# Two halves of an attention output projection placed side by side on TensorE

## The diff under test

On TensorE both halves of the projection of the item before now stand ahead of the first unit. On ScalarE the first chunk of unit a comes after the normalisation of the first half of the queries. On VectorE the scales of the output weights and the addition of the second half come ahead of the chunks of unit a. Item 0 keeps its order.

```diff
@@ TensorE, item(i)
                 a, b, c = units_of(i)
-                if i:
-                    out_project(i - 1, 0)
+                for t in range(HALVES):
+                    if i:
+                        out_project(i - 1, t)
                 if a is not None:
                     unit(a, i)
                 if i == 0:
                     value_transposes(0)
-                if i:
-                    out_project(i - 1, 1)
                 if b is not None:
                     unit(b, i)
                 p_transposes(i)
@@ ScalarE, item(i)
                 exps(i, 1, range(REP))
-                if a is not None:
+                if i == 0:
                     first_chunk(a)
-                if i == 0:
                     values_hi(0)
                 normalise(i, 0, range(REP))
+                if i and a is not None:
+                    first_chunk(a)
                 normalise(i, 1, range(0, 2))
                 if not last:
                     scored_hi(i + 1)
@@ VectorE, item(i)
                 inverse(i, 1)
+                for kind, g, k in ready_in(i):
+                    dequant(kind, g, k)
+                if i:
+                    accumulate(i - 1, 1)
                 if a is not None:
                     chunks(a)
                 if i == 0:
                     values_lo(0)
                     for h in range(RAWS, REP):
                         dequant("o", 0, h)
-                for kind, g, k in ready_in(i):
-                    dequant(kind, g, k)
-                if i:
-                    accumulate(i - 1, 1)
```

## The program it belongs to

```python
x = x + 0.5 * _L0_ffn_ref(_layernorm(x, axis=-1), L0_ffn_base_W, ...)      # 28 experts, top 2, LoRA rank 8
x = x + _L0_attn_ref(_layernorm(x, axis=-1), L0_attn_q_codes, ...)
x = x + 0.5 * _L0_ffn_ref(_layernorm(x, axis=-1), L0_ffn_base_W, ...)

def _L0_attn_ref(hidden_states, ...):          # hidden_states (8, 256, 512), NH 32, NKV 8, HD 128
    q = hidden_states @ _dequant(q_codes, q_scales)
    k = hidden_states @ _dequant(k_codes, k_scales)
    v = hidden_states @ _dequant(v_codes, v_scales)
    ...
    q = _rope(q)
    k = _rope(k)
    ...
    scores = jnp.einsum('bhqd,bhkd->bhqk', q, k) * scale + mask[None, None]
    attn = jax.nn.softmax(scores, axis=-1)
    out = jnp.einsum('bhqk,bhkd->bhqd', attn, v)
    out = out.transpose(0, 2, 1, 3).reshape(b, s, NH * HD)
    return out @ _dequant(o_codes, o_scales)
```

## The kernel as it stood

| what | value |
|---|---|
| median of 3 runs | 1352.71 us (1352.32 to 1352.81) |
| profiled execution, its own time | 1352.32 us |
| its span in the trace | 1350.5 us |
| TensorE matmul busy | 1307.4 us (97%) |
| VectorE busy | 1118.9 us (83%) |
| ScalarE busy | 918.8 us (68%) |
| GpSimd busy | 803.3 us (59%) |
| granted TensorE clock | 0.992 of full speed |

### Its profile

One profiled execution on the slowest core, in us unless ns is written; L12 is line 12 of the kernel. 1 busy time (PEld: TensorE's weight loads), 2 busy tenths in 40 slices (PEclk: granted clock), 3 DMA queues, 4 the chain that ended last, 5 costly groups with the idle time before them and its releaser, 6 DMA issues.

```text
span 1350.5 us, 21489 instructions
## 1 busy us (share of the span) xinstructions
PE 1307.4 (97%) x7040; PEld 1112.4 (82%) x7040; DVE 1118.9 (83%) x2038; ACT 918.8 (68%) x2464; POOL 803.3 (59%) x652
## 2 busy tenths in 40 slices
PE   6989799999999999999999999999999999998998
PEld 5867578888888888888888888888888888887887
DVE  6667789888988898889888988898889888885664
ACT  4555467777777777777777777777777777776441
POOL 0013287776777677767776777677767776870000
PEclk9999889999999999999999999999999999999999
DMA  7011122322232223222222232223222222210011
GB/s 241 16 32 48 31 57 70 80 63 54 71 79 63 56 70 79 63 56 71 79 63 56 71 79 63 56 71 79 63 56 71 79 63 56 71 48 0 32 48 47
DMA packets 49582, 86.05 MB, mean 64 GB/s; under 512 B 7616, under 2 KB 8512, under 8 KB 49472
## 3 DMA queue, kind: packets, MB, share of 16 engines
q1 hardware_dynamic: 49472, 84.68, 23.3%
HBM read 38.52 MB, written 4.19 MB: 32 GB/s over the span
## 4 chain that ended last, share of the span: by engine, by line
PE 90%; DVE 6%; ACT 2%; issue 1%; DMA 0%; SPq 0%; DVEq 0%; ACTq 0%
PE ps L408 18%; PE ps L409 17%; PE ps L410 17%; PE ps L519 13%; PE ps L520 12%; PE ps L544 4%; PE ps L567 4%; PE ps L560 2%; DVE bn L844 1%; PE ps L528 1%; DVE qT L992 1%; PE ps L414 1%; PE ps L463 1%; DVE x L952 1%; DMA x<-x_in 0%
## 5 line engine op out<-in xcount | busy, mean ns | idle before, releaser
L992 DVE SCALAR_TENSOR_TENSOR qT<-ps,qks,qT 128x512 f32<-128x512 f32 x384 | 287.2, 748 | 48.2 <-ACT qT L733 20.1
L519 PE MATMUL ps<-xT_hi,codes 128*128 128x512 f32 x768 | 309.9, 403 | 10.0 <-ACT kT L733 3.1
L520 PE MATMUL ps<-xT_lo,codes 128*128 128x512 f32 x768 | 302.5, 394 | 0.0
L740 ACT ACTIVATE probs<-ps,nmax 128x128 f32<-128x128 f32 (+1 forms) x512 | 209.3, 425 | 117.0 <-DVE nmax L1019 117.0
L1138 POOL TENSOR_TENSOR qT<-qT,cosq 128x512 f32<-128x512 f32 x128 | 165.7, 1295 | 111.6 <-DMA swap<-qT 70.2
L408 PE MATMUL ps<-w_hi,oT_hi 128*128 128x512 f32 (+1 forms) x544 | 215.9, 397 | 2.8 <-DVE oT_lo L878 2.8
L409 PE MATMUL ps<-w_hi,oT_lo 128*128 128x512 f32 (+1 forms) x544 | 212.4, 390 | 0.0
L410 PE MATMUL ps<-w_lo,oT_hi 128*128 128x512 f32 (+1 forms) x544 | 212.1, 390 | 0.0
L648 ACT ACTIVATE oT_hi<-ps 128x512 fp32r<-128x512 f32 (+1 forms) x144 | 86.2, 598 | 165.7 <-PE ps L410 128.1
L750 ACT ACTIVATE probs<-probs,rinv 128x128 f32<-128x128 f32 (+1 forms) x512 | 191.4, 467 | 0.0
L519 PEld LDWEIGHTS ps<-xT_hi,codes 128*128 128x128 f32 x768 | 145.8, 190 | 44.2 <-issue 6.7
(11 more groups left out here) (107 smaller groups left out, 2922.3 us busy)
## 6 DMA issues: line engine op xcount, KB each, us to landing
swap<-qT SPq DMA_DIRECT2D x256, 128.0 KB, 2.3
raw<-qkv_codes SPq DMA_DIRECT2D x48, 256.0 KB, 3.4
swap<-kT SPq DMA_DIRECT2D x64, 128.0 KB, 2.3
raw<-o_codes SPq DMA_DIRECT2D x32, 256.0 KB, 2.9
scl<-o_scales SPq DMA_DIRECT2D x32, 256.0 KB, 3.3
out<-x SPq DMA_DIRECT2D x8, 512.0 KB, 2.8
x<-x_in SPq DMA_DIRECT2D x1, 2560.0 KB, 13.6
qT<-f_weights SPq DMA_DIRECT2D x8, 256.0 KB, 6.0
```

The lines of the kernel that those rows point to most:

```text
L519: pe.matmul(to, codes[:, u, c, :], xT_hi[:, duo, c, :], start=True, stop=False, skip_group_check=True)
L520: pe.matmul(to, codes[:, u, c, :], xT_lo[:, duo, c, :], start=False, stop=True, skip_group_check=True).then_inc(p_done, 1)
L740: mm = act.activation(probs[:, at:at + w], s_ps[:, at:at + w], ACT.Exp, bias=nmax[:, t, h:h + 1], accum_out=rsum[:, t, h:h + 1])
L992: dve.scalar_tensor_tensor(out=to, in0=bank_of((n, c)), scalar=scale_of(n, c), in1=to, op0=ALU.mult, op1=ALU.add).then_inc(ev_done, 1)
```

## Forecast, written ahead of the run

The prediction took TensorE to bound the kernel where the change acts. Losses of about 0.55 us per even and 1.0 us per odd item make about 50 us over 32 pairs, giving 1400 us, range 1373 to 1422.

## On the chip

The edit cost 3.6% of the run time.

The changed kernel takes 1400.98 us (median, 1400.04 to 1402.31) where the kernel before takes 1352.51 us on the same chip: 1.036 times as long, with a 95% interval of 1.0343 to 1.0378. That is 48.5 us slower.

A forecast was written before the change was run, and what follows sets the result against it.

The forecast's parts named there:

- TensorE bounds the kernel and has nothing to win: On TensorE, over nearly all items: it waited only 2.5 us for other engines, so hardly anything can be won.
- A wait for the low part of the second half's input: At the projection's second half on TensorE: waiting for oT_lo loses under 0.1 us in even items, about 0.5 us in odd.
- About 0.5 us more before the transposes of the probabilities: After the two units on TensorE: the first unit starts 2.73 us later, so the transposes lose about 0.5 us.
- three waits at the same height: Before the transposes: VectorE's chunks, ScalarE's chain and a bank wait fall in the same half microsecond, in parallel.
- a bank wait of unit b's third chunk: In the second unit on TensorE: its third chunk waits for a bank, inside the same half microsecond.
- ScalarE's chain: On ScalarE: it releases the second row of transposes at about 719.65, which started at 719.19 before; the same 0.5 us.
- the transposes' own wait: At the first transposes: they reuse the third chunk's bank, which VectorE ends at 719.0; about 0.5 us lost.
- The sum: Over the items: an even one loses about 0.55 us, an odd one about 1.0, and 32 pairs about 50 us.
- the move of the addition of the second half: On VectorE: adding the second half earlier gives nothing back, since nothing on TensorE waited for it.
- The way to the other side: Waits overlap with slack the timeline doesn't show, TensorE stays fed, time stays at 1353 us; chance of same 0.04.

## Afterwards

### Why the prediction was right

The forecast was 1400 us and slower; measured were 1400.98 us against 1352.51 before. The main cause: the second half of the output projection, moved ahead of the item's first unit, starts that unit (unit a) 2.7 us later, with VectorE's and ScalarE's work on that unit, and on the probabilities behind it, due at the same time as before. TensorE waits. Shown by removal: with the changed order kept and those waits cut (low part of the projection's input earlier, evictions of unit a at 256 of 512 columns, two of four normalisations of the second rows left out) the kernel took 1353.95 us, against 1352.04 for the kernel before beside it.

- TensorE bounds the kernel and has nothing to win. It holds: TensorE's share of the chain that ended last was 90% before, and the best of the runs in the new order only came back to the old time. The forecast took TensorE's waits before the change as 2.5 us, which are those before matmuls alone; weight loads waited another 8.2 us in the same 980 us, which changes nothing here.
- A wait for the low part of the second half's input: forecast 0.5 us in odd items and under 0.1 in even ones. In the odd items the first weight load of the second half waited up to 0.6 us for VectorE's low part, and the units start 0.48 us late against the pace of the kernel before; in the even items 0.03 us. With that low part written first, the interval that ends in an odd item fell by 0.47 us, and the kernel took 1389.91 us.
- About 0.5 us more before the transposes of the probabilities, in all items. It measured 0.51 us in both: the eight matmuls of the second unit, from the first start to the last, take 2.09 us where they took 1.59 us. The forecast counted three waits at the same height, VectorE's evictions, ScalarE's normalisations and a bank wait of unit b's third chunk, and not their sum. That was the step that decided the size. Shortening ScalarE's chain alone, by two normalisations moved ahead of the first unit's first chunk, gave nothing (1400.64 us). Shortening VectorE's evictions of the first unit alone, to 256 of 512 columns, gave 12.7 us (1388.24 us), and 20.2 us of waits for ScalarE came up where 45.2 us of bank waits had stood. With both shortened, and the low part first, the even item was back at 17.10 us against 17.08.
- Which of the three is first was not as told. The forecast put the transposes' own wait in front, for the bank that the first unit's last chunk leaves. In the trace the second unit's second and third chunk wait first, for the banks of the first unit's second and third (0.25 and 0.56 us of idle weight load), and the transposes follow at the old pace. The forecast named the third chunk alone. The evictions behind both waits are the same, but that the bank waits also come to half a microsecond is in part luck.
- ScalarE's chain was put at the same half microsecond. It ended about 0.2 us before its transposes needed it. (The parts that the forecast lists for it add up to 3.80 us where it used 3.86, which changes nothing.)
- The sum: 0.55 and 1.0 us forecast, 0.53 and 1.00 us measured, times 32 pairs. The forecast's own terms give 49.6 us and so 1402 us, rounded to 1400; that it lies within 1 us of the measured time is luck, as single items differ from their like by up to 2 us.
- The forecast priced the move of the addition of the second half at nothing, and did not say what it is worth that ScalarE's first chunk moves. With TensorE's order changed alone the kernel took 1478.01 us, so the moves on ScalarE and VectorE together carry 77 us in the new order; how much of it is either one's was not measured. With ScalarE's move the normalisations of the first rows start 11.7 us after the last transposes, and without the moves 15.9 us after them, behind the first unit's first chunk.
- The way to the other side, slack that the timeline doesn't show, did not occur: the items are longer, by 0.53 or 1.00 us (medians).

My expectations after the result were weaker than the forecast. The low part first, two normalisations moved ahead of unit a and its evictions halved were together to bring back everything and brought 29 us (1371.65 us), because the first two of these edits meet on ScalarE in odd items, where the first unit's first chunk comes 0.6 us later than with the low part alone moved; a run with one normalisation left out instead of two moved reached 1364.97 us and showed a third wait behind the two, the one before the value products, on the same ScalarE chain through unit b's first chunk and VectorE's low parts. Only with 0.45 us more cut from that chain did the time return, to within 1.9 us. The same cuts were not made in the kernel before, where TensorE waits so little that they could hardly gain much.

The profile's busy share would have hidden all this. TensorE's matmuls are busy 97% of the span before and 96% after, but in the same 980 us (250 to 1230) they number 5275 before and 5047 after, 4.3% fewer (these lines give the stretch and the busy time and number of instructions of matmuls, weight loads, VectorE, ScalarE and GpSimd, then clock, DMA share and GB/s; first before, then after):

```profile
250.00:1230.00 980.00, 977.17 (x5275) 837.40 (x5274) 864.77 (x1334) 722.02 (x2084) 712.62 (x576) 1.00 0.25 65
```

```profile
250.00:1230.00 980.00, 966.47 (x5047) 790.39 (x5046) 832.18 (x1273) 689.01 (x1980) 681.59 (x556) 1.00 0.25 64
```

The Trainium skill, Perfetto Trace Analysis, section Identifying the Most-Contended Engine, says that the matmul busy share is not a good measure of how close a kernel is to the roofline, since matmuls are pipelined, and to use the share of the peak arithmetic rate and the busy share of weight loads instead. This trace agrees as to the weight loads: they are busy 837 us of those 980 before and 790 after, 5.6% less, while the matmuls' busy time falls by 1.1% only.

### What to carry to other kernels

When a block of TensorE's work is moved, list for each block behind it how long after its start the other engines hand over what comes next, and compare with the slack in the old order: here, in the even items, VectorE's evictions of the first unit came 2.4 us later, and the bank that the second unit's third chunk takes had been free 1.8 us before it was needed. Waits that end at nearly the same moment count once in the sum, and that is also why removing one of them gives little or nothing: cut them together before calling the cause wrong. Where the order must be changed, move the work of the other engines that does not need the delayed block ahead of it; those moves together were worth 77 us here.

### What the runs showed of the hardware

An eviction of a chunk by VectorE takes 750 ns for 512 columns and 484 ns for 256 (128 partitions, PSUM to SBUF with an addition), so half the columns save 35% of it and not half. A late weight load costs more than the late start of its own matmul: in the odd item the second half's first matmul starts 0.33 us late against the run with the low part first, the next one 0.44 us, and the first unit 0.48 us (medians over the odd items). Nearly all waits show at the weight loads, and they add up to more than was lost: between 250 and 1230 us of the changed kernel matmuls waited 6.5 us and weight loads 75.1 us (2.5 and 8.2 us before the change), where TensorE lost 1.53 us in each pair of items, about 42 us.
